# TensorE's program as a loop of six pairs on fixed slots, with rings for the weights

## What was changed

TensorE's program is written out for the first four pairs, then runs ten turns of a loop with six pairs in it, then the tail. All operands in the loop have fixed addresses: goods has six slots in place of seven; wm_ring holds the main weights of six pairs, to which ScalarE copies one pair (128 x 256 float32) after each pair's last sigmoid; wx holds six pairs in place of 64, and GpSimd fills it in chunks of three pairs, four copies to a chunk, in place of four copies per eight pairs. TensorE's waits in the loop compare with a register that holds the pair's number. One semaphore for each of the four pooled steps stands in place of one for all, and the first z bank's wait is for the third sigmoid step of the pair before in place of three waits, one by one.

```diff
-G_SLOTS = 7
+RING = 6
+TURNS = 10
+FILL = PAIRS - RING * TURNS
+G_SLOTS = RING
...
-WX_CHUNK = 8
-WX_AHEAD = 2
+WX_CHUNK = 3
+WX_AHEAD = RING // WX_CHUNK
...
-        wx = sb("wx", [P, UNITS // 2, 3, 16])
+        wx = sb("wx", [P, RING * 4, 3, 16])
+        wm_ring = sb("wm_ring", [P, RING, HM, PAIR_U])
...
                 if j == 2:
-                    sp.wait_ge(act_done, 4 * i + 1)
+                    sp.wait_ge(z_done, 4 * i + 4)
                 if j == 3:
-                    sp.wait_ge(act_done, 4 * i + 3)
+                    sp.wait_ge(z_read, i + 1)
...
+                        f, s = divmod(j, 2)
+                        sp.wait_ge(pooled[f][s], POOLED_FROM[f][s] + p - G_SLOTS + 1)
...
+                pairs = min(WX_CHUNK, PAIRS - WX_CHUNK * k)
+                of = slice(4 * WX_CHUNK * k, 4 * (WX_CHUNK * k + pairs))
+                to = 4 * WX_CHUNK * (k % WX_AHEAD)
                 rows = slice(32 * r, 32 * r + 32)
-                nc.gpsimd.tensor_copy(wx[rows, of, 0::2, HX * r:HX * r + HX], wxd[rows, of, :, :]).then_inc(wx_step, 1)
-                pool.wait_ge(wx_step, 4 * k + r + 2)
+                laid = nc.gpsimd.tensor_copy(wx[rows, to:to + 4 * pairs, 0::2, HX * r:HX * r + HX], wxd[rows, of, :, :])
+                if r < 3:
+                    laid.then_inc(wx_step, 1)
+                    pool.wait_ge(wx_step, 3 * k + r + 2)
+                else:
+                    laid.then_inc(wx_laid, pairs - (k == 0))
+                    pool.wait_ge(wx_laid, WX_CHUNK * k + pairs - 1)
...
+                nc.gpsimd.tensor_tensor(stack[:, q % 2, :], rest[:, :], mid[:, :], ALU.subtract).then_inc(
+                    stack_made, STACK_FROM + 1 if q == 0 else 1)
+                k = q // WX_CHUNK + 2
+                if k * WX_CHUNK < PAIRS:
+
+                    for r in ((0,), (1,), (2, 3))[q % WX_CHUNK]:
+                        pool.wait_ge(stack_made, STACK_FROM + q + 1)
+                        pool.wait_ge(x_done, WX_CHUNK * (k - 1))
+                        lay_out(k, r)
...
+            def weights(slot, row, v):
+
+                rows = slice(row, row + 32)
+                if slot >= FILL:
+                    return wm_ring[rows, slot % RING, :, v]
+                return wm[rows, (PAIR_U * slot + v) // RUN, :, (PAIR_U * slot + v) % RUN]
+
+            def products(p, slot, loaded):
+
+                pe.wait_ge(pick_loaded, 16)
+
+                pe.wait_ge(goods_loaded[slot % G_SLOTS], loaded)
+                if slot >= 1:
+
+
+                    pe.wait_ge(z_read, p)
...
-                        if s == 0 and p >= 1 and r < 3:
-
-                            pe.wait_ge(act_done, 4 * (p - 1) + r + 1)
                         for c in range(4):
-                            u = PAIR_U * p + 4 * s + c
-                            last = nc.tensor.matmul(z_bank(p, r)[32 * c:32 * c + 32, N * s:N * s + N],
-                                                    wm[32 * r:32 * r + 32, u // RUN, :, u % RUN],
-                                                    goods[32 * r:32 * r + 32, p % G_SLOTS, 4 * s + c, :],
+                            last = nc.tensor.matmul(z_bank(slot, r)[32 * c:32 * c + 32, N * s:N * s + N],
+                                                    weights(slot, 32 * r, 4 * s + c),
+                                                    goods[32 * r:32 * r + 32, slot % G_SLOTS, 4 * s + c, :],
                                                     start=True, stop=True)
                         if s == 1:
...
+            def products_x(p, slot):
+                if slot == 0:
+
+                    pe.wait_ge(bias_kept, 2)
+                    pe.wait_ge(wx_laid, 1)
+                elif slot % WX_CHUNK == 0:
+                    pe.wait_ge(wx_laid, p)
+                if slot >= LAG:
+
+                    pe.wait_ge(pooled[0][0], p)
+                elif slot >= 1:
+
+                    pe.wait_ge(actx_done, p)
+                for s in range(2):
+                    for c in range(4):
+                        left = wx[:, 4 * (slot % RING) + c, s:s + 2, :].rearrange("p b m -> p (b m)")
+                        last = nc.tensor.matmul(x_ps[32 * c:32 * c + 32, 0:N], left,
+                                                goods[:, slot % G_SLOTS, 4 * s + c, :], start=s == 0, stop=s == 1)
+                last.then_inc(x_done, 1)
...
+            def row_sums(p, slot):
+
+                a = (slot - 1) % A_SLOTS
+                if slot < LAG or slot == PAIRS:
+
+                    pe.wait_ge(actx_done, p)
+                if slot >= LAG + 1:
+
+                    pe.wait_ge(pooled[1][1], p)
+                elif slot >= 2:
+
+                    pe.wait_ge(w_kept, p - 1)
+                for step in range(3):
+                    for t in range(4):
...
+            def spread(p, slot, f):
+
+                q = slot - LAG
+                if f == 0:
+                    pe.wait_ge(stack_made, p)
+                    if slot <= PAIRS:
 
                         pe.wait_ge(actx_done, p)
-                    if p >= LAG:
-
-                        pe.wait_ge(pooled, 4 * (p - LAG) + 1)
-                for c in range(4):
-                    left = wx[:, 4 * p + c, s:s + 2, :].rearrange("p b m -> p (b m)")
-                    last = nc.tensor.matmul(x_ps[32 * c:32 * c + 32, 0:N], left,
-                                            goods[:, p % G_SLOTS, 4 * s + c, :], start=s == 0, stop=s == 1)
-                if s == 1:
-                    last.then_inc(x_done, 1)
-
-            def row_sums(p, step):
-                if step == 0:
-                    if p >= 1:
+                    if q >= 1:
+
+                        pe.wait_ge(pooled[1][0], p)
+                else:
+                    if slot <= PAIRS:
 
                         pe.wait_ge(w_kept, p)
-                    if p >= LAG:
-
-                        pe.wait_ge(pooled, 4 * (p - LAG + 1))
-                    pe.wait_ge(act_done, 4 * p + 4)
-                if step == 2:
-                    pe.wait_ge(actx_done, p + 1)
-                for t in range(4):
-
-                    if step < 2:
-                        first = N * (t // 2)
-                        left, right = w2m[:, step, :], act[:, p % A_SLOTS, 2 * (t % 2) + step, first:first + N]
-                    else:
-                        left, right = w2x[:, t, :], actx[:, p % A_SLOTS, :]
-                    last = nc.tensor.matmul(w_ps[32 * t:32 * t + 32, 0:N], left, right,
-                                            start=step == 0, stop=step == 2)
-                if step == 2:
-                    last.then_inc(w_done, 1)
-
-            def spread(q, f):
-                if q == 0 and f == 0:
-                    pe.wait_ge(pick_loaded, 16)
-                if f == 0:
-                    pe.wait_ge(part_step, 4 * q + 4)
-                p = q + LAG
-                if f == 0:
-
-                    pe.wait_ge(actx_done, min(p, PAIRS))
-                    if q >= 1:
-                        pe.wait_ge(pooled, 4 * q - 1)
-                else:
-
-                    pe.wait_ge(w_kept, min(p, PAIRS))
-                    pe.wait_ge(pooled, 4 * q + 2 if p <= PAIRS else 4 * q)
+                    if slot >= PAIRS:
+
+                        pe.wait_ge(pooled[0][1], p)
...
+            for p in range(FILL):
+                products(p, p, 64)
+                if p >= LAG:
+                    spread(p, p, 0)
+                if p >= 1:
+                    row_sums(p, p)
+                products_x(p, p)
+                if p >= LAG:
+                    spread(p, p, 1)
+
+            pair, loaded = pe.alloc_register("pair"), pe.alloc_register("loaded")
+            pe.reg_mov(pair, FILL)
+            pe.reg_mov(loaded, 64)
+            with pe.Fori(0, TURNS):
+                for slot in range(FILL, FILL + RING):
+                    p = pe.snap(pair, min_val=FILL, max_val=PAIRS - 1)
+                    products(p, slot, pe.snap(loaded, min_val=64, max_val=64 * (TURNS + 1)))
+                    spread(p, slot, 0)
+                    row_sums(p, slot)
+                    products_x(p, slot)
+                    spread(p, slot, 1)
+                    pe.reg_add(pair, pair, 1)
+                    if slot == RING - 1:
+                        pe.reg_add(loaded, loaded, 64)
+
+            row_sums(PAIRS, PAIRS)
+            for p in range(PAIRS, PAIRS + LAG):
+                spread(p, p, 0)
+                spread(p, p, 1)
...
+            def to_ring(p):
+
+                first = p * PAIR_U % RUN
+                if p >= FILL + RING:
+                    sc.wait_ge(z_done, 4 * (p - RING + 1))
+                nc.scalar.activation(wm_ring[:, p % RING, :, :], wm[:, p * PAIR_U // RUN, :, first:first + PAIR_U],
+                                     ACT.Identity)
...
-                    last.then_inc(act_done, 1)
+                    if r == 2:
+                        last.then_inc(z_read, 1)
                 sc.wait_ge(x_done, p + 1)
```

(110 more changed lines are left out.)

## What the kernel has to compute

```python
outer = jnp.einsum('bi,bnj->bnij', candidate_ad, goods).reshape(Bs, Ns, Ks * Ks)
k_b = jnp.broadcast_to(candidate_ad[:, None, :], (Bs, Ns, Ks))
h1 = jnp.concatenate((k_b, goods, outer), axis=-1)
act = jax.nn.sigmoid(h1 @ W1 + b1)
weight = act @ W2 + b2
out = jnp.sum(goods * weight, axis=1)
```

## Where the time went without the edit

| | before |
|---|---|
| time, median of 3 (lowest to highest) | 294.63 us (294.57 to 295.82) |
| profiled execution: its own time, span | 291.83 us, 289.8 us |
| TensorE matmul busy | 268.4 us (93%), 7492 records |
| TensorE weight loads | 161.6 us, 7492 records |
| VectorE, ScalarE, GpSimd busy | 194.3, 206.3, 195.9 us |
| shares of the chain that ended last | PE 86%, ACT 4%, issue 4%, DVE 3%, DMA 2% |

### One profiled run, no edit

How to read it: one execution, slowest core, us unless ns; L and a number is a source line. 1 busy time by engine, 2 the same in 40 slices (tenths; PEclk the granted TensorE clock), 3 DMA queues, 4 the chain that set the end, 5 groups by cost and what they waited for, 6 DMA issues and landing times.

```text
span 289.8 us, 18036 instructions
## 1 busy us (share of the span) xinstructions
PE 268.4 (93%) x7492; PEld 161.6 (56%) x7492; DVE 194.3 (67%) x1108; ACT 206.3 (71%) x598; POOL 195.9 (68%) x293
## 2 busy tenths in 40 slices
PE   7999989989998989999899998999999999989942
PEld 2335655655655556666566665666666555656620
DVE  0970576766766667777667776667777666767766
ACT  2978867768866867787767777777877866877720
POOL 9902866767766777776667766777776665757770
PEclk9999999999999999999999999999999999999995
DMA  5952977766776777777667776777777866765000
GB/s 194 313 195 81 271 206 215 190 195 196 217 198 193 202 192 218 217 226 217 188 196 218 227 225 172 209 215 221 227 228 208 226 198 190 210 183 182 7 0 9
DMA packets 38240, 55.60 MB, mean 192 GB/s; under 512 B 4240, under 2 KB 37904, under 8 KB 38032
## 3 DMA queue, kind: packets, MB, share of 16 engines
q1 hardware_dynamic: 37872, 54.15, 64.1%
q10 hardware_dynamic: 288, 0.32, 0.3%
HBM read 54.19 MB, written 0.26 MB: 188 GB/s over the span
## 4 chain that ended last, share of the span: by engine, by line
PE 86%; ACT 4%; issue 4%; DVE 3%; DMA 2%; DVEq 0%
PE z_ps L293 29%; PE w_ps L338 25%; PE x_ps L315 16%; PE s_ps L361 6%; PE x_ps L361 6%; ACT wm L398 3%; DVE goods L446 3%; PE s_ps L293 2%; DMA act<-w_outer 2%; ACT wxd L398 1%; ACT act L410 1%; PE x_ps L271 1%; PE z_ps L258 0%; PE w_ps L278 0%; PE w_ps L361 0%
## 5 line engine op out<-in xcount | busy, mean ns | idle before, releaser
L410 ACT ACTIVATE act<-z_ps,bias 128x200 f32<-128x200 f32 x448 | 149.6, 439 | 55.9 <-PE z_ps L293 55.8
L446 DVE CUSTOM_DVE_ANT_0 goods<-s_ps,goods 128x200 f32<-128x200 f32 x252 | 81.8, 362 | 37.5 <-PE w_ps L361 37.5
L228 POOL TENSOR_SCALAR top<-whole,consts 128x200 bf16<-128x200 f32 x64 | 50.1, 782 | 67.5 <-DVE whole L438 67.4
L293 PE MATMUL z_ps<-goods,wm 32*32 32x200 f32 x3584 | 91.9, 354 | 2.8 <-issue 2.6
L293 PEld LDWEIGHTS z_ps<-goods,wm 32*32 32x32 f32 x3584 | 57.9, 145 | 24.2 <-issue 17.5
L446 DVE CUSTOM_DVE_ANT_0 goods<-x_ps,goods 128x200 f32<-128x200 f32 x128 | 41.7, 363 | 34.5 <-PE s_ps L361 34.2
L315 PE MATMUL x_ps<-goods,wx 128*32 128x200 f32 x1024 | 58.1, 334 | 3.3 <-issue 2.4
L338 PE MATMUL w_ps<-act,consts 128*32 128x200 f32 x1024 | 57.3, 339 | 2.0 <-DVE out_stage L446 1.4
L232 POOL TENSOR_SCALAR mid<-rest,consts 128x200 bf16<-128x200 f32 x64 | 50.1, 783 | 6.3
L361 PE MATMUL s_ps<-stack,pick_sb 64*128 64x200 bf16 x252 | 43.8, 254 | 1.9 <-DVE out_stage L446 1.5
L315 PEld LDWEIGHTS x_ps<-goods,wx 128*32 128x32 f32 x1024 | 35.5, 109 | 14.3 <-issue 5.9
(11 more groups left out here) (43 smaller groups left out, 187.2 us busy)
## 6 DMA issues: line engine op xcount, KB each, us to landing
goods<-goods_t SPq DMA_DIRECT2D x256, 200.0 KB, 3.0
act<-cand_r SPq DMA_DIRECT2D x1, 1024.0 KB, 5.3
act<-cand_u SPq DMA_DIRECT2D x1, 256.0 KB, 2.7
out_t<-out_stage SPq DMA_DIRECT2D x4, 64.0 KB, 2.5
consts<-small ACTq DMA_DIRECT2D x1, 164.5 KB, 5.3
act<-w_outer ACTq DMA_DIRECT2D x1, 144.0 KB, 5.5
pick_sb<-pick SPq DMA_DIRECT2D x1, 128.0 KB, 2.6
```

Of the source, the lines that this page charges most:

```text
L228: nc.gpsimd.tensor_scalar(top[:, :], whole[:, q % 2, :], m1, None, ALU.mult).then_inc(part_step, 1)
L293: last = nc.tensor.matmul(z_bank(p, r)[32 * c:32 * c + 32, N * s:N * s + N], wm[32 * r:32 * r + 32, u // RUN, :, u % RUN], goods[32 * r:32 ...
L410: last = nc.scalar.activation(act[:, p % A_SLOTS, r, N * s:N * s + N], z_bank(p, r)[:, N * s:N * s + N], ACT.Sigmoid, bias=bias[:, r, p, s ...
L446: last = nc.vector.tensor_tensor_reduce(goods[:, q % G_SLOTS, v, :], s_bank(q, f, s)[:, N * i:N * i + N], goods[:, q % G_SLOTS, v, :], 1.0 ...
```

## A guess before measuring

The prediction took TensorE to bound the kernel (86% of the chain that ended last): 294.6 - 12 (late instructions removed) + 1 (register waits and jumps) = about 283.5 us, range 272 to 305 us.

## On the chip

The edit saved 5.9% of the run time.

The changed kernel takes 277.65 us (median of 4, 277.33 to 278.92) against 295.23 us (294.57 to 296.09) for the kernel before: a ratio of 0.941, 95% interval 0.937 to 0.945, that is 17.6 us less. The profiled execution took 277.33 us with a span of 275.5 us; the profiled one of the kernel before took 291.83 us, so that the two profiles stand 14.5 us apart. Medians are of all executions, and ratios with an interval leave out the executions in which a kernel ran slower than its fastest ones.

The account below looks back on a forecast made before the run.

Parts of the forecast that it names:

- A pair that nothing disturbs takes 3.69 us; some 20 us are disturbance: TensorE's pairs: undisturbed 3.69 us, but 4.26 and 3.98 us in two stretches; 0.3 to 0.5 us a pair lost, some 20 us.
- The holes are late instructions: TensorE's holes, such as one of 0.85 us that no semaphore explains, were taken for instructions arriving late; 0.97 MB were loaded.
- The body stays near the engine: TensorE's loop body, about 1,350 instructions or 88 KB: if it stays near the engine, nothing is fetched for ten turns.
- 60% of the 20 us, 12 us won; 11 us net: Of TensorE's 20 us of disturbance, 60% or 12 us counted as won, less 1 us for register waits and jumps.
- The waits on registers and ten jumps, 1 us together: TensorE's loop: register waits and ten jumps back cost 1 us together in the likeliest case.
- ScalarE's copies fit: ScalarE: 62 copies of about 0.5 us each fit into its idle time of about 0.9 us a pair.
- GpSimd's smaller copies fit: GpSimd: its smaller copies fit because it waits 67.5 us for VectorE.
- The strongest way to the other side: TensorE's loop: body not kept, ten jumps add 17 us, or register waits 0.25 us a pair; about 312 us; slower 0.29.

## Afterwards

### Why the gain came, and where the prediction was right or wrong

**The main cause.** TensorE set the end (86% of the chain that ended last), and it was kept waiting for its own instructions. In the written-out kernel they are loaded as it runs, 0.97 MB in all, through DMA engines that the goods transfers keep 70% busy, and blocks of them came late. The loop's body of six pairs stays with the engine, so that only 0.18 MB are loaded. Four measurements show it. In the trace before, all 14 holes of 0.3 us and more in TensorE's chain between 35 and 262 us end 1.3 to 1.5 us after a 16 KB packet of instructions has landed. With the loop written out and all else kept, the load went back to 0.97 MB and the time to 290.3 us, on a chip where a kernel that differs from the changed one only in leaving out 54 of ScalarE's copies took 277.6 us: 12.7 us for the loop alone. With goods transfers of an eighth of the size and the same 0.97 MB of instructions, the written-out form of the changed kernel ran without a single late pair, 273.2 against 290.6 us for the kernel before; the kernel before with such transfers went from 298.2 to 279.0 us. And with twelve pairs in the loop's body the queue moved 1.11 MB, TensorE stood still for 4.4 and 2.9 us at a jump back, and the kernel took 323.4 us. The rest of the 17.6 us, some 5 us, comes from other parts of the change, and no run singles out which.

**"A pair that nothing disturbs takes 3.69 us; some 20 us are disturbance": right, the total with luck.** The sum over 57 pairs of what lay above 3.70 us (the excess) was 20.3 us in the profiled execution before and 3.8 us after, and the undisturbed pair stayed at 3.7 us. The records of two stretches of 40 us (1052 and 1125, at 112 to a pair) show pairs of 4.26 and 3.98 us, which is 0.57 and 0.29 us too much, where the prediction said 0.3 to 0.5; over 64 pairs that makes 18 to 37 us, and "some 20" took the low end without a reason. TensorE's 93% busy hid the loss. Holes on "issue" are only some 10 of the 20.3 us; the rest lies in phases that took longer while matmuls still ran.

**"The holes are late instructions": right.** The landings of the packets show it, as said above. The sizes fit too: 0.97 MB in 59 packets is 16 KB each, 253 instructions of 65 bytes. A pair is 224 matmul and weight-load instructions, so a block lasts about 1.13 undisturbed pairs, 4.2 us, and in the trace before a packet started every 4.5 us. The Trainium skill, page "Runtime: NRT & Kernel Launch", section "Instruction fetch mechanics", says that engines refill in blocks of 16 KiB; the trace agrees, its packets are 16,384 bytes. The section also calls the cost of crossing a block "mostly hidden"; here the trace differs, with up to 20 us of 290 not hidden. Only the written-out form of the changed kernel with light goods transfers had all of it hidden.

**"The body stays near the engine": right, and it was the step that could have turned the sign.** About 1,350 instructions (88 KB) stayed: the nine jumps back took 0.21 to 0.23 us each, and no instruction packet started in the last eight turns. About 2,700 (175 KB) didn't stay: there the four jumps took 3.9 to 4.4 us. The limit lies between; no run here places it. The same section of the Trainium skill says that a taken branch whose target isn't in "the current 2-page window" must fetch before execution goes on. The twelve-pair loop shows such a stall; the six-pair loop, which jumps back over more than five blocks of 16 KB without one, differs from that sentence.

**"60% of the 20 us, 12 us won; 11 us net": too small.** Measured were 17.6 us. The loop alone gave 12.7 us, in the one group that has it with and without; that is near the forecast, and with the jumps' 3.1 us added back it is about 15.8 us of lateness removed against the 12 us forecast. There was no reason for the 60% but caution: if the instructions are no longer loaded, all lateness goes, and what stays is the price of the loop itself. The larger part of the miss, some 5 us, is a gain beside the loop that the prediction did not have (below). In the two profiled executions, which stand 14.5 us apart, the excess of the pairs fell by 16.5 us, and the kernel after lost some 2 us at its start and end.

**"The waits on registers and ten jumps, 1 us together": too small.** The waits cost nothing that shows: pairs within a turn take 3.69 to 3.70 us, as undisturbed pairs with constant waits do. A turn's end costs 0.34 us (every sixth period was about 4.03 us): 0.17 us of hole and 0.18 us of slower first products. Ten turns have nine jumps back, 3.1 us in all and most of the excess of 3.8 us that the changed kernel has. (Nine, where the prediction counted ten.)

**A loss that the prediction left out.** The first products of a pair now wait for the third sigmoid step of the pair before. That costs nothing later on, but at the start the chain of waits runs three times through 2.03 us of ScalarE's sigmoids, where before it did so once. From the first products of the first pair to those of the fourth it took 10.15 us in place of 9.49 us, a loss of 0.7 us.

**A gain that the prediction left out.** Part of the gain isn't the loop's. Written out, the changed kernel still stood at 0.977 (0.964 to 0.990) of the kernel before, and written out with seven goods slots, on another chip, at 0.968 (0.961 to 0.974), where the whole change stands at 0.941. Six slots in the kernel before changed nothing (289.2 against 288.8 us). This gain too is in the lateness, since undisturbed pairs take 3.69 to 3.70 us in all these kernels: with light goods transfers the kernel before kept 7.6 us of excess, and the written-out changed kernel had none. TensorE's weight loads that carry a wait fell from 542 to 352 in the written-out program, and its instructions that only wait from 321 to 158; that fewer waits let TensorE make up for a late block sooner would fit, but it is only argued. Which of TensorE's waits, SyncE's waits before two of the four goods transfers, ScalarE's ring or GpSimd's chunks does it stays open.

**"ScalarE's copies fit": right.** There are 60, where the prediction counted 62, and they take 473 ns each against the 0.5 us forecast. With 54 of the 60 left out the kernel took 277.6 us, within 0.1% of the changed kernel's 277.65 us, though the two were timed in different groups. They use idle time: ScalarE's idle before the sigmoids fell by 24.6 us, and its busy time rose by 16.7 us over a span 14.3 us shorter. GpSimd's smaller copies fit as forecast: 88 in place of 32, with its busy time at 197.3 in place of 195.9 us, and TensorE's waits in the profile show none for them.

**The strongest way to the other side: right in kind, priced too low.** The prediction gave a body that isn't kept 1.7 us for each jump, 17 us in all. Twelve pairs in a body cost 8.5 to 9.5 us above 3.7 at each of four jumps, some 36 us. The kernel took 323.4 us, 25 us more than the kernel before beside it, and TensorE's mean granted clock was 0.939 where it is 0.985 in the changed kernel. The other half of this way, 0.25 us a pair for waits on registers, did not show.

### What to carry to other kernels

Where TensorE is 90% busy and still slower than its best pair, count records per stretch and look for holes on "issue" beside a large instruction queue and a busy DMA: here the instruction stream competed with the data, and a loop with fixed addresses took it away. Whether a hole is a late block can be read from the trace: it ends shortly after a packet of the instruction queue has landed. Size the body so that it stays with the engine and check the instruction queue's bytes after; here a body too large (323.4 us) was far worse than no loop (290.3 us). A copy on an engine with idle time is a cheap way to get the fixed addresses.

### What the runs showed of the hardware

- With the DMA engines 70% busy, a late instruction block of 16 KB made a hole of 0.3 to 1.1 us in TensorE's chain, which ended 1.3 to 1.5 us after the block had landed; at a DMA share of about 0.20 the 59 blocks cost 7.6 us in the kernel before and 0 us in the written-out form of the changed kernel. A block's packet took as long in all three (medians of 1.05 to 1.09 us).
- With full goods transfers, kernels that load their instructions as they run scatter more: the kernel before ranged over 292.9 to 303.2 us in one group and 281.2 to 293.1 us in another, the kernels with six pairs in the loop over 277.3 to 278.9 and 276.9 to 279.0 us. The written-out kernel with light transfers stayed within 272.8 to 274.4 us.
- A jump back cost 0.34 us with the body of six pairs, which is held, and 8.5 to 9.5 us with that of twelve, which isn't.
- Waits on a register's value cost TensorE nothing that shows against waits on constants: undisturbed pairs take 3.69 to 3.70 us with either.
